# Gathers of token rows in a mixture-of-experts layer: ten ahead and then one per result sent, in place of twenty ahead and then four per five

**Profiler page.** One profiled execution on the slowest core, in us unless ns is written; L12 is line 12 of the kernel. 1 busy time (PEld: TensorE's weight loads), 2 busy tenths in 40 slices (PEclk: granted clock), 3 DMA queues, 4 the chain that ended last, 5 costly groups with the idle time before them and its releaser, 6 DMA issues.

```text
span 466.1 us, 9190 instructions
## 1 busy us (share of the span) xinstructions
PE 422.4 (91%) x3457; PEld 225.6 (48%) x3457; DVE 320.7 (69%) x739; ACT 245.2 (53%) x390; POOL 153.8 (33%) x178
## 2 busy tenths in 40 slices
PE   8999899999999999999999989539888887999995
PEld 4555423333333333242676767326555554666674
DVE  6879898999999998935377976036665243445457
ACT  1566678788888878877642324113332233333162
POOL 3068201230303030303010107745555565553500
PEclk9999999999999999999999989959998998999999
DMA  7500000000000000000110932258798897887092
GB/s 261 215 4 2 1 1 2 0 2 1 1 0 1 1 1 2 1 1 0 46 45 8 352 123 75 80 163 283 258 349 279 281 300 254 273 282 271 30 368 84
DMA packets 20535, 54.81 MB, mean 118 GB/s; under 512 B 4513, under 2 KB 8825, under 8 KB 20491
## 3 DMA queue, kind: packets, MB, share of 16 engines
q1 hardware_dynamic: 16075, 45.81, 28.6%
q0 software_dynamic: 4416, 8.41, 5.3%
HBM read 49.74 MB, written 8.13 MB: 124 GB/s over the span
## 4 chain that ended last, share of the span: by engine, by line
PE 63%; DVE 13%; another core or an unknown queue 11%; issue 6%; ACT 3%; DMA 2%; POOL 0%; DVEq 0%; POOLq 0%; ACTq 0%; SPq 0%
PE PM L1380 13%; PE M L1333 6%; PE EP L1367 6%; PE EP L1370 6%; PE EP L1480 5%; PE EP L1627 5%; PE PM L1333 3%; PE PM L1649 2%; PE EP L1288 2%; PE PM L1660 2%; DMA w<-in_w 1%; PE PM L1228 1%; PE EP L1304 1%; PE PM L1554 1%
## 5 line engine op out<-in xcount | busy, mean ns | idle before, releaser
L675 ACT ACTIVATE QS<-EP 128x1024 f32<-128x1024 f32 x128 | 124.1, 1022 | 26.5 <-PE EP L1370 26.1
L854 DVE TENSOR_REDUCE mx<-M 128x1 f32<-128x512 f32 x171 | 111.5, 683 | 7.4 <-PE M L1333 4.2
L1627 PE MATMUL EP<-w,QS 128*128 128x352 f32 (+1 forms) x244 | 68.4, 487 | 2.4 <-issue 1.3
L1380 PE MATMUL PM<-QS,VA 128*32 128x512 f32 x512 | 68.2, 605 | 0.0
L724 ACT ACTIVATE OT<-EP 128x176 f32<-128x176 f32 x46 | 14.7, 319 | 100.1 <-PE EP L1627 62.7
L854 DVE TENSOR_REDUCE mx<-PM 128x1 f32<-128x512 f32 x85 | 58.1, 683 | 4.4 <-PE M L1333 4.1
L1333 PE MATMUL M<-KT,QT 64*128 64x512 bf16 x171 | 51.8, 384 | 0.3 <-ACT QTB L631 0.3
L1367 PE MATMUL EP<-QT,KT 64*128 64x512 bf16 x256 | 49.0, 377 | 0.5 <-ACT QS L675 0.2
L1370 PE MATMUL EP<-QTB,xh 34*128 34x512 bf16 x256 | 48.9, 377 | 0.0
L1649 PE MATMUL PM<-w,QS 112*64 112x128 f32 (+1 forms) x360 | 25.7, 282 | 25.4 <-issue 13.9
L1480 PE MATMUL EP<-segu,QSB 128*128 128x352 f32 x128 | 41.9, 471 | 0.3 <-issue 0.2
(11 more groups left out here) (286 smaller groups left out, 621.0 us busy)
## 6 DMA issues: line engine op xcount, KB each, us to landing
w<-in_w SPq DMA_DIRECT2D x61, 544.0 KB
w<-ychoice SPq DMA_DIRECT2D x8, 512.0 KB, 6.7
segu<-in_segu SPq DMA_DIRECT2D x1, 1408.0 KB, 10.0
x<-in_x SPq DMA_DIRECT2D x2, 512.0 KB, 5.0
wide<-in_wmod SPq DMA_DIRECT2D x1, 1024.0 KB, 7.2
h2rows<-qkv SPq DMA_DIRECT2D x2, 512.0 KB, 2.9
out<-x SPq DMA_DIRECT2D x8, 128.0 KB, 2.2
sedn<-in_sedn SPq DMA_DIRECT2D x1, 640.0 KB, 11.2
```

What stands on the lines that cost most here:

```text
L675: nc.scalar.activation(PT[n % 3][:, 2 * p:2 * p + 2, :], EP[p][:, :, :], ACT.Exp, scale=HD ** -0.5).then_inc(e_done, 1)
L854: nc.vector.tensor_reduce(out=mx[:, u % 2, q, j, c:c + 1], in_=src, axis=AX.X, op=ALU.max).then_inc(m_free, 1)
L1380: ins = mm(PV[HP * j:HP * j + HP, :], VA[:, tt, g, :], PT[n % 3][:, j, :], start=tt == 0, stop=tt == NT - 1)
L1627: ins = mm(BANK[b][lo:lo + n, 0:I13], XGT[b][:, c * P + lo:c * P + lo + n], w[:, r, c * I13:(c + 1) * I13], start=c == 0, stop=c == NC - 1)
```

**Starting point.**

- median of 3 runs: 468.24 us (467.27 to 468.69)
- the profiled execution: its own time: 467.82 us
- its span, first to last instruction: 466.1 us
- instructions: 9190
- PE busy: 422.4 us (91%)
- DVE busy: 320.7 us (69%)
- ACT busy: 245.2 us (53%)
- POOL busy: 153.8 us (33%)
- mean granted clock of TensorE: 0.976 of full speed

**Reference program.**

```python
logits = x @ gate_w.T
probs = softmax(logits)
weights, sel = top_k(probs, 4)                      # 60 experts, 4 per token
cw = zeros((M, 60)).at[arange(M)[:, None], sel].add(weights)
def step(acc, (w13_e, w2_e, cw_e)):
    gu_e = x @ w13_e.T                              # 256 -> 352
    h = silu(gu_e[:, :176]) * gu_e[:, 176:]
    return acc + cw_e[:, None] * (h @ w2_e.T)       # 176 -> 256
sparse = scan(step, zeros_like(x), all 60 experts)
shared = silu(gu[:, :704]) * gu[:, 704:] @ se_down_w.T   # times a sigmoid gate
x = x + gb * (shared + sparse)
```

**Change tried.** The number of gathers issued before the first send falls from 20 to 10 (`FIRST`). In the loop over blocks, every send of the blocks 0 to 35 now has one gather ahead of it, that of the block ten further on, where before four in five had one, that of a block twenty down to thirteen further on. The buffers, the tables, the semaphores and all other engines' programs are the same; POOL issues the same 46 gathers and 46 sends. A gather into a buffer that was used before (from the twenty-first on) waits for the transpose of the rows that lay in it, as before.

```diff
-    XBUFS = 2 * RING
+    XBUFS, FIRST = 2 * RING, RING
...
             pool.wait_ge(s_tab, 1)
-            for e in range(XBUFS):
+            for e in range(FIRST):
                 rows_of(e, e, xg_ld[e])
             pool.wait_ge(s_tab, 2)
-            ahead = XBUFS
             for e in range(NBLK):
-                if ahead < NBLK and ahead < XBUFS + 4 * e // 5:
-                    pool.wait_ge(m_xt, ahead - XBUFS + 1)
+                ahead = FIRST + e
+                if ahead < NBLK:
+                    if ahead >= XBUFS:
+                        pool.wait_ge(m_xt, ahead - XBUFS + 1)
                     rows_of(ahead, ahead % XBUFS, xg_ld[ahead % XBUFS])
-                    ahead += 1
                 pool.wait_ge(m_yev, e + 1)
                 send(e, e % BUFS)
```

**Forecast.** The prediction took POOL's bursts of indirect DMAs, which make PE's down matmuls complete late, as the bound. Profiled 467.82 - 11.1 (first burst) + 9.5 (loop) = 466.2 us, median 466.4, range 461.5 to 470.5.

**Effect.** New time over old: 0.9893, so faster.

The changed kernel takes 463.06 us (median of 7 runs, 462.12 to 464.46) where the kernel before took 468.24 on the same chip (7 runs, 466.12 to 470.18): ratio 0.9893, interval 0.9865 to 0.9921.

What follows compares the result with a forecast made beforehand.

Steps and rivals of the forecast that it cites:

- What bounds the loop: Expert stage: PE's down matmuls complete late while POOL issues indirect DMAs, mostly 0.7 to 0.9 us after the burst's end.
- another core: Profile's label on the 12.13 us wait before DVE takes the first results; read as a releaser the profile misses.
- The rule that the prediction set against itself: Skill page: PE waits for no one, so gathers cannot hold it; first results stay at 307.10, sum 467.8 + 9.5.
- Nine gathers leave the first burst: Start of the expert stage: eleventh gather ends the burst, first send moves from 308.40 to 297.3, -11.1 us.
- Nine gathers enter the loop: The 18 bursts after the first send hold 71 DMAs in place of 62: 122.1 us against 112.62, +9.5 us.
- light pairs that end early: Loop pairs with 8 instructions, not 16, in the down matmuls' second part; three of five take 5.55 us each.
- the bursts behind them: Loop bursts of four after an early light pair, with PE behind: some 0.2 us more than 7.08 each.
- the last, of three: Last of the loop's 18 bursts, a light pair with three DMAs: 4.8 us on time, 5.6 late; 5.6 taken.
- step two: Loop: right if bursts take 7.0 to 7.15 us and the nineteenth begins near 419; mis-sized before 416 or after 422.
- Rows fetched later: Loop gathers issued about one burst before their transpose: cover 9.0 us, landing bounded by 2.46 and 6.87, cost 0.
- the waits: Waits for the table's second half before the eleventh gather and for earlier transposes (m_xt): both already met, 0.
- The tail: Part after 421 us: keeps its order and its wait for weights, 0.

Runs made afterwards that it cites:

- e1: Kernel before, with POOL waiting after eleven of its twenty first gathers until the first pair's down matmuls are counted; 472.78 us in one run.
- e12: Kernel before, with a short memset on POOL ahead of each of gathers 12 to 20 of its first burst; 472.28 us in one run.
- e2: Changed kernel, with nine memsets on POOL behind the eleventh gather, where the moved gathers had stood; 472.64 us in one run.
- e3: Changed kernel, with nine plain DMAs of 128 rows issued by POOL behind the eleventh gather; 472.07 us in one run.
- e9: Changed kernel run again without any edit; 464.27 us, ratio 0.994 to the kernel before.
- e7: Changed kernel with eight gathers ahead in place of ten; 469.00 us, ratio 1.001 to the kernel before.
- e8: Changed kernel with order send, send, gather, then a POOL wait for the next pair's down matmuls before the second gather; 463.40 us, 0.987 of before.
- e11: Changed kernel with both gathers after the two sends and a POOL wait for the next pair's down matmuls; 459.45 us, 0.983 of before.
- e10: Changed kernel with a short POOL memset ahead of the third DMA of each burst of four; 455.84 us, 0.977 of before.

**Why the prediction was right, and where its sizes were off.**

The time lies inside the stated range and 0.9 us below the forecast's own narrower one (464 to 467.5).

**What bounds the loop.** The reading that the burst holds `m_y` was right (e1), and so was the distrust of the label "another core". The prediction left open why POOL holds PE; the runs narrow it: indirect DMAs issued 0.30 us apart hold PE's matmuls (in the first burst only from about the ninth on), the same DMAs 0.9 us apart don't (e12), nor do memsets or plain DMAs of POOL (e2, e3). The rule that the prediction set against itself would have left the first results at 307.10; they came at 295.06, so as it was applied there the measurement goes against it. By the rule of the Trainium skill, page "SBUF — State Buffer", section "Who interferes with whom", PE waits for no one at those ports; the forecast's doubt that it is the port is neither confirmed nor refuted by these runs.

**Nine gathers leave the first burst: right.** -10.9 for -11.1. The first results came 1.40 us behind the burst, inside the 0.9 to 1.76 that were set as bounds.

**Nine gathers enter the loop: mis-sized**, +7.2 for +9.5. Term by term against its seventeen bursts of four and one of three (these terms add up to 121.9; the prediction's 122.1 comes of rounding):

| kind | bursts | forecast, us | measured, us |
|---|---|---|---|
| light pairs that end early | 3 | 16.7 | 16.1 (5.52, 5.31, 5.31) |
| the bursts behind them | 3 | 21.8 | 23.5 (7.46, 8.00, 8.01) |
| ordinary, results before or at the burst's end | 3 | 21.2 | 18.7 (6.26, 6.23, 6.25) |
| other bursts of four | 8 | 56.6 | 55.9 (6.91 to 7.06) |
| the last, of three | 1 | 5.6 | 5.6 |

Three of five light pairs saved, every second one, as said, and the same three did in e9. What failed is the assumption that all ordinary bursts of four hold the results to their end: three didn't, worth 2.5 us, and no row of the kernel before had shown one. The bursts behind the light pairs were 1.6 us dearer in all than put, which hid part of that. Their mean granted clock was 0.82, 0.86 and 0.89, so they lay in part at the lower of its two levels (1.2 and 2.4 GHz), while PE idled 2.65 of the first one's 7.46 us; in the three of 6.2 us it was 1.00. No run separates the clock's share from PE's lag. The lag behind the eight others was 0.68 to 0.81 us, as forecast. By the prediction's own signs step two holds only in part: the nineteenth burst began at 416.14, just inside the 416 that it had set, 1.2 us of it because the whole stage began earlier.

**Rows fetched later, and the waits: right.** From 296 to 417 us no transpose waits for a gather's DMA, and no wait for the table shows on POOL. e7 shows that the cover was real and small: with two gathers fewer ahead it was gone, at a landing of 5.4 us.

**The tail: put at 0, measured -1.4** (18.89 in e9, so -1.1). In the kernel before, the burst that starts at 425.25 takes 5.80 us, in the changed kernel its counterpart 4.37; the 6.87 us wait for weights ahead of it in the earlier trace rows has left the chain. No run tested why. **The first 278 us** gave 1.2 us in this profile, and e9's first gather is at 278.79: in the thirteen other profiles than the one of before it starts between 277.17 and 279.48, so this is scatter that no step could have had.

So of the 4.1 us between the forecast for the profiled execution (466.2) and its time, the loop made 2.3, the tail 1.4, the start of the span 1.2, the first burst -0.2, and the end -0.6. The start belongs to no step of the prediction; the tail's 0 rested on its wait for weights staying, and that wait went.

**What stays open.** Why the first eight gathers of the first burst held nothing. How long a hole must be, whether a pause without a memset does the same (the waits of e8 and e11 suggest it), and which part of an indirect DMA's issue holds PE.

**What to carry to other kernels.**

Where a consumer is released by "another core" on one core, look at what stops at that moment on every queue: here it was the last of a row of indirect DMAs, and the matmuls' modelled ends hid it. Moving work from one burst to another gained 1.1% (0.6% when repeated) and went back to nothing with two gathers fewer ahead, when the rows came late (e7). Breaking the bursts up gained another 1.8% with every DMA still in place: a pause of about 1 us per burst on the issuing engine more than paid for itself.

**What the runs showed of the hardware that was not expected.**

- Indirect DMAs issued by POOL 0.30 us apart delay the completion of PE's matmuls: 17.6 us between two pairs' results beside thirteen of them (311.40 to 329.01, e12), and ACT, which waits for other matmuls, idles 14.08 us in the first burst of the kernel before. The first eight of that burst delayed nothing. With holes of 0.93 us between the DMAs PE gives a pair's results every 4.5 to 4.8 us (e12).
- After a wait that it really had to wait for, POOL starts its next indirect DMA 0.76 to 0.80 us later (e8, e10, e12), where 0.30 us lie between two issues that wait for nothing.
